# Constant operand rows set in the first stage, first steps loaded in groups, and a hint for TensorE's jump back

## The edit

The four operand tiles move to memory that is held through the earlier stages. GpSimd sets the ones rows and makes the pairwise sums, VectorE sets the zero padding, and SyncE copies the selector, all in the first stage. In the max-plus stage the first units go out as 6 transfers for a group of 8 (then 7) units of an operand, each of 16 partitions, where 2 transfers of 48 partitions a unit stood. GpSimd's loads of its own rows come before its memsets of the output tiles. TensorE's loop gets `hint_back_edge=True`.

```diff
 class Shared (hold_weights)
+        self.ax, self.vx = (ctx.enter_context(self.nc.sbuf_tensor(n, [P, self.D // UNIT, BANK], BF16))
+                            for n in ("ax", "vx"))
+        self.awt = ctx.enter_context(self.nc.sbuf_tensor("awt", [P, 2, UNIT, 2, P], BF16))
+        self.vwt = ctx.enter_context(self.nc.sbuf_tensor("vwt", [P, 2, UNIT // 2, 2, P], BF16))
...
 stage_prepare, SyncE, after its 14 loads
+                sp.wait_ge(wt_pad, 4)
+                for n in range(2):
+                    for g in range(2):
+                        for p0 in (0, HALF):
+                            sp.dma_start(s.awt[p0:p0 + SEL, n, :, g], io["sel"]).then_inc(const_in, 16)
...
 stage_prepare, GpSimd
-                pool.memset(s.wt[:, :, D:D + 1], 0.0).then_inc(w_done, 1)
+                for x in (s.vx, s.ax):
+                    for p0 in (PAD, HALF + PAD):
+                        pool.memset(x[p0:p0 + PAD], 1.0).then_inc(ones_set, 1)
+
+                pool.wait_ge(ones_set, 4)
+                pool.wait_ge(const_in, 8 * 16)
+                for n in range(2):
+                    for g in range(2):
+                        for p0 in (0, HALF):
+                            pool.tensor_tensor(s.vwt[p0:p0 + SEL, n, :, g], s.awt[p0:p0 + SEL, n, 0:UNIT:2, g],
+                                               s.awt[p0:p0 + SEL, n, 1:UNIT:2, g], ALU.add).then_inc(pick_done, 1)
...
 stage_prepare, VectorE, first
+                dve.memset(s.wt[:, :, D:D + 1], 0.0).then_inc(w_done, 1)
+                for w in (s.awt, s.vwt):
+                    for p0 in (PAD, HALF + PAD):
+                        dve.memset(w[p0:p0 + PAD], 0.0).then_inc(wt_pad, 1)
...
 stage_tropical, SyncE
+                def load_first(x, units, begin, width, arrived):
+
+                    u0, u1 = units
+                    k = part_of(u0)
+                    sp.sem_inc(arrived[k], (GROUP[k] - PARTS) * X_IN)
+                    for p0, lo, hi in halves(width):
+                        for m in range(PARTS):
+                            of = s.dxs_d[m, u0 * UNIT:u1 * UNIT, begin + lo:begin + hi]
+                            sp.dma_start(x[p0 + m * UNIT:p0 + (m + 1) * UNIT, u0:u1, 0:hi - lo],
+                                         of.rearrange("(u j) t -> j u t", j=UNIT)).then_inc(arrived[k], 16)
...
-                sp.wait_ge(pad_done, 4)
-                sp.wait_ge(wt_pad, 4)
-                for n in range(2):
-                    for g in range(2):
-                        for p0 in (0, HALF):
-                            sp.dma_start(awt[p0:p0 + SEL, n, :, g], io["sel"]).then_inc(const_in, 16)
                 load_vwt(0)
                 load_awt(0)
-                for u in range(NU - 1):
-                    load_vx(0, u)
-                    load_ax(0, u)
+                for units in ((0, 8), (8, NU - 1)):
+                    load_first(vx, units, v_begin(0), VW, vx_in)
+                    load_first(ax, units, 0, AW, ax_in)
                 sp.wait_ge(room_clear, 4)
...
 stage_tropical, TensorE
-                pe.wait_ge(const_in, 8 * 16)
-                pe.wait_ge(pick_done, 8)
-                pe.wait_ge(pad_done, 4)
...
-                with pe.Fori(0, NC * SPANS) as i:
+                with nc.Fori(0, NC * SPANS, engines=(mybir.EngineType.PE,), hint_back_edge=True) as i:
                     span(i)
```

More of the change, by code:

```diff
@@ L35 @@
 A_WIDE, V_WIDE = 976, 992
+BANK = 512
 def steps(eng, n, body):
@@ L138, in stage_prepare @@
         cut_done = sem("p_cut_s")
+        const_in, ones_set, wt_pad, pick_done = sem("p_const"), sem("p_ones"), sem("p_wt_pad"), sem("p_pick")
         NLOAD = 14
@@ L770, in stage_tropical @@
     NU = D // UNIT
-    BANK = 512
     AW, VW = A_WIDE, V_WIDE
@@ L790, in sem @@
             return ctx.enter_context(nc.semaphore(name))
[L792 to L795, removed]
+        ax, vx, awt, vwt = s.ax, s.vx, s.awt, s.vwt
         row = sb("t_row", [P, XR, VW])
@@ L802, in stage_tropical @@
         vchain = [ctx.enter_context(nc.psum_tensor(f"t_vchain{g}", [P, 2 * BANK], F32)) for g in range(2)]
-        const_in, pad_done, wt_pad, pick_done = sem("t_const"), sem("t_pad"), sem("t_wt_pad"), sem("t_pick")
         ax_in = [sem("t_ax_in0"), sem("t_ax_in1"), sem("t_ax_in2")]
@@ L933, in _ @@
             def _(pool):
[L934 to L939, removed]
                 NL = 2 * D // GR
@@ L949, in _ @@
                 load_rows(1)
+                for x in (*aout, *vout):
+                    pool.memset(x[:], 0.0).then_inc(room_clear, 1)
                 for half in range(2):
@@ L1059, in _ @@
             def _(dve):
[L1060 to L1068, removed]
                 dve.sem_inc(v_maxed, 2 * XR)
```

## What the kernel has to compute

```python
x = x + gnn(layernorm(x), adj, ...)          # first half
xx = layernorm(x)                            # 16384 rows of 256
t = max over d of (xx[:, None, :] + Wt[None, :, :]) + bt     # 16384 x 1024, the max-plus product
cvx = max over 8 lines of (t * slope + offset);  ccv = min over 8 lines
trop = s * cvx + (1 - s) * ccv
fused = g * trop + (1 - g) * gelu(xx @ Wc + bc);  g = sigmoid(xx @ Wg + bg)
x = x + fused @ Wd + bd
```

## Baseline

| | |
|---|---|
| time, median of 3 runs | 14793.03 us (14786.18 to 14797.0) |
| profiled execution | 14784.11 us, span 14781.7 us |
| busy: VectorE, ScalarE, GpSimd, TensorE | 95%, 92%, 75%, 72% |
| VectorE's four memsets in the max-plus stage | 3.47, 3.47, 1.76 and 1.76 us |
| ScalarE's last step of the max-plus stage | starts 12364.2 us |

### Its profile

How to read it: one execution, slowest core, us unless ns; L and a number is a source line. 1 busy time by engine, 2 the same in 40 slices (tenths; PEclk the granted TensorE clock), 3 DMA queues, 4 the chain that set the end, 5 groups by cost and what they waited for, 6 DMA issues and landing times. The chain is left out here.

```text
span 14781.7 us, 234897 instructions
## 1 busy us (share of the span) xinstructions
PE 10611.1 (72%) x53340; PEld 3983.8 (27%) x53340; DVE 14068.9 (95%) x12935; ACT 13556.3 (92%) x15112; POOL 11115.4 (75%) x4680
## 2 busy tenths in 40 slices
PE   8995566666666666666666666666666666999998
PEld 5664111111111111111111111111111112444454
DVE  6774999999999999999999999999999998999998
ACT  3444899999999999999999999999999998999997
POOL 2333999999999999999999999999999980000000
PEclk9996999999999999999999999999999999999999
DMA  1116787888888888888887888888788874111111
GB/s 58 45 45 222 257 276 272 276 272 275 274 270 272 272 274 275 273 275 279 272 275 273 278 270 272 270 275 275 270 275 272 276 268 140 46 54 47 54 49 42
DMA packets 1058791, 3220.76 MB, mean 218 GB/s; under 512 B 116248, under 2 KB 342304, under 8 KB 1055654
## 3 DMA queue, kind: packets, MB, share of 16 engines
q1 hardware_dynamic: 987180, 2784.16, 56.9%
q0 software_dynamic: 70784, 426.00, 7.8%
HBM read 3045.97 MB, written 163.79 MB: 217 GB/s over the span
## 5 line engine op out<-in xcount | busy, mean ns | idle before, releaser
L1051 ACT ACTIVATE t_achain<-t_achain 128x976 f32<-128x976 f32 x12240 | 10736.2, 1254 | 169.0 <-PE t_achain L999 168.9
L1084 DVE SCALAR_TENSOR_TENSOR t_vchain<-t_row,cut,t_vchain 128x992 f32<-128x992 f32 x9144 | 10680.0, 1250 | 103.5 <-PE t_vchain L999 58.5
L999 PE MATMUL t_achain<-t_ax,t_awt 64*128 64x464 bf16 (+1 forms) x24576 | 4778.0, 379 | 3576.3 <-ACT t_achain L1051 3133.7
L967 POOL TENSOR_TENSOR t_grun<-t_grun,t_grow 128x1600 f32<-128x1600 f32 x2040 | 7268.4, 3563 | 6.8
L999 PE MATMUL t_vchain<-t_vx,t_vwt 64*128 64x512 bf16 (+1 forms) x18432 | 3623.5, 375 | 113.3 <-DVE t_vchain L1084 79.4
L999 PEld LDWEIGHTS t_achain<-t_ax,t_awt 64*128 64x128 bf16 x24576 | 1178.7, 93 | 7872.7 <-ACT t_achain L1051 7703.6
L970 POOL TENSOR_SCALAR t_grun<-t_grun,wt 128x1600 f32<-128x1600 f32 x2040 | 3239.2, 1588 | 0.1
L999 PEld LDWEIGHTS t_vchain<-t_vx,t_vwt 64*128 64x128 bf16 x18432 | 909.1, 93 | 1059.3 <-DVE t_vchain L1084 1009.1
L1271 PE MATMUL f_chain<-f_t,f_diag 128*128 128x512 f32 x1536 | 803.1, 649 | 219.1 <-ACT f_chain L1386 186.0
L1373 ACT ACTIVATE f_piece<-f_t,f_rel,coef 128x1024 f32<-128x1024 f32 x768 | 919.2, 1229 | 0.2 <-DVE f_ccv L1488 0.2
L345 POOL TENSOR_TENSOR g_sqa<-g_sq 128x512 f32<-128x512 f32 x32 | 40.6, 1268 | 670.1 <-ACT g_sq L475 670.1
(11 more groups left out here) (129 smaller groups left out, 6713.9 us busy)
## 6 DMA issues: line engine op xcount, KB each, us to landing
t_row<-dx_scratch SPq DMA_DIRECT2D x4608, 496.0 KB, 5.7
t_grow<-dx_scratch POOLq DMA_DIRECT2D x256, 1600.0 KB, 10.8
f_t<-t_scratch SPq DMA_DIRECT2D x128, 512.0 KB, 3.6
t_scratch<-t_vout SPq DMA_DIRECT2D x74, 496.0 KB, 5.1
t_vx<-dxs_scratch SPq DMA_DIRECT2D x591, 48.0 KB
t_vx<-dxs_scratch SPq DMA_DIRECT2D x591, 45.0 KB
dxs_scratch<-n_part SPq DMA_DIRECT2D x96, 256.0 KB, 3.8
t_scratch<-t_aout SPq DMA_DIRECT2D x50, 488.0 KB, 4.6
```

The source lines that it names most:

```text
L967: pool.tensor_tensor(grun[:, f], old, src, ALU.add).then_inc(g_moved, 1)
L999: mm = pe.matmul(chain[:, lo:hi], weights[p0:p0 + HALF], x[p0:p0 + HALF, 0:hi - lo], start=first, stop=True, skip_group_check=True)
L1051: act.activation(achain[g][:, 0:AW], achain[g][:, 0:AW], ACT.Relu).then_inc(a_relued, 1)
L1084: ins = dve.scalar_tensor_tensor(chain, row[:, r], cut, chain, ALU.max, ALU.max)
```

## On the chip

Run time stayed within half a per cent, down by 0.42%.

The changed kernel took 14727.67 us (median of 6, 14719.84 to 14734.51) against 14788.15 us before (median of 6 on the same chips): ratio 0.9958, 95% interval 0.9946 to 0.9971, so 60.5 us or 0.4% faster. The profiled execution's span is 14723.2 us against 14781.7 us.

A forecast was written before the change was run, and what follows sets the result against it. Past the max-plus stage's head, ScalarE and VectorE, both about full, were taken to bound the kernel. Savings of 48 + 10 + 40 less 13 us lost gave 85 us saved: 14,708 us, range 14,665 to 14,755.

The forecast's parts named there:

- The gains: In the max-plus stage: 48 us from its head, 10 from VectorE's rows coming earlier, 40 from the loop hint.
- the price of the first stage: First stage, 41.3 us long, takes the moved memsets, selector copies and sums and ends near 54: 13 us lost.
- The head: Max-plus stage's opening to TensorE's first matmul, 72.9 us: early constants and grouped loads save 42 to 54 us.
- VectorE's rows: Max-plus stage, first steps: rows queued behind the first loads come earlier with grouped issue, saving 5 to 15 us.
- The hint: TensorE's max-plus loop: hides most of 56.3 us in 11 unexplained waits; 40 us counted, zero if it does nothing.

## Looking back

### Why the prediction was right, and which terms were off

The forecast was faster, 14,708 us with a range of 14,665 to 14,755; the kernel took 14727.67 us. Direction and range held, but the saving of 60.5 us was smaller than the 85 forecast, and the place in the range is in part luck, since errors cancelled. The gains came out 20 us larger than forecast, the price of the first stage was 22 us larger (35 in place of 13), and a loss of 25 us in the last stage was not counted at all. With the gains as forecast the kernel would have come out near 14,748 us, just inside the range.

**Main cause of the gain.** ScalarE and VectorE, which are full through the max-plus stage, started earlier and no longer stopped where TensorE's loop jumps back: ScalarE's waits for TensorE fell from 168.9 to 50.2 us. TensorE's first matmul came 23.4 us after the stage's opening in place of 72.9 (49.4 saved), ScalarE's wait before its fifth step of the stage fell from 25.3 to 5.7 us (19.6 saved), and the loop itself took 49.5 us less. Against this stand 35.0 us in the first stage and 24.7 us in the last.

**The head: right.** The forecast was 42 to 54 us for TensorE's earlier start, 42 of them from the constants (memsets and selector copies) that leave its path. With the constants set early but the first steps loaded a unit at a time, TensorE started 34.6 us after the opening: the constants are worth 38.3 us and the groups 11.2 (8 to 11 over the kernels with groups).

**VectorE's rows: too small.** VectorE can't take its first step before rows that SyncE loads behind all first units. I gave 10 us for their coming earlier; it was 19.6, in ScalarE's wait. With the loads a unit at a time, ScalarE's wait went back to 25.9 us and VectorE's first step from 31 to 62 us after the opening. The rows share the queue with those units, and SyncE's issuing of the second groups took 7.5 us where 14 pairs of loads had taken about 21.

**The hint: right in kind, a little small.** TensorE sat 56.3 us in 11 waits that nothing explained, one for each jump back of its loop of 12 rounds, and I counted 40 us of them. Without the hint the changed kernel showed 11 such waits of 58.2 us, its loop took 54 us longer, and the kernel 14773.41 us, so nearly every microsecond of these waits was on the path of ScalarE and VectorE. The Trainium skill, "Runtime: NRT & Kernel Launch", section "Instruction fetch mechanics", says that a taken branch to code outside the window that is loaded costs a fetch before the engine goes on. The 11 waits of up to 7.8 us at 11 jumps agree with it. The hint takes them away; how it does so, no run shows.

**The first stage: the step that failed.** I let GpSimd's work run beside VectorE's and put the stage's end at the end of GpSimd's program, 13 us later. It ended 35.0 us later, and GpSimd, done at 49.0, was idle for the last 27 of its 76.3 us. What I left out is that the two engines did not run side by side: VectorE's eight adds, 2.2 us before, took 25.6 us, and TensorE's transposes, which wait for VectorE, began at 49.1 us in place of 13.3. With one wait that keeps GpSimd back until VectorE has made the differences, the adds took 2.19 us, the transposes began at 20.0, and the stage ended at 65.8 us, with GpSimd's own 45 us of work now behind that wait. About 6.8 us of the delay are VectorE's own memsets, which put its first add from 7.4 to 14.2 us (I had said about 13). The Trainium skill, "SBUF — State Buffer", section "Who interferes with whom", has a port pair that GpSimd shares with VectorE's copies and one-input operations in their two-port modes, held for a whole instruction. The traces agree: one-input adds and copies ended with GpSimd's 6.9 us memsets, while a two-input VectorE operation that began inside such a memset took its usual 3.36 us; the page also says that a GpSimd instruction which only writes does not hold a two-input operation, and that one which reads does. Beside GpSimd's sums, which read, a two-input subtraction took 4.15 us in place of 2.29. That the adds ran in a two-port mode is not shown.

**The last stage: missing.** Its source is unchanged and I counted nothing. It took 24.7 us more, from VectorE's waits in its own loop: the change left VectorE's program seven instructions shorter ahead of that loop, and after each of the five jumps back the second instruction of the body waited 3.6 to 3.9 us. A round took 296.3 us in place of 291.9, and five times 4.4 are 22 us. With seven tiny memsets put in front, which bring the loop back to its old place, the waits were gone, the stage took 2412.0 us in place of 2434.3 (2409.6 before the change), and the kernel 14700.28 us. The hint is not the cause: without it the stage still took 2434.5 us. Why just this place is bad (where blocks of code begin in memory) was not measured. The seven instructions do not bring back the last 2.4 us; that is within what one stage varies between executions here (the unchanged second and third stage took 1382.8 to 1389.0 us).

### What to carry to other kernels

Work that moves to a stage where its engine is idle is not free for that: look at what the other engines do at that moment, and keep GpSimd's memsets away from VectorE's one-input operations that others wait for. Waits on "issue", as many as a large loop has jumps back, are worth a hint when engines that are full stand behind them. After any change that adds or removes instructions, compare the stages that were not touched too: a loop that moved by seven instructions cost 40% as much as the whole change brought.

### What the runs showed of the hardware that I had not expected

- VectorE's adds went at GpSimd's pace, not at a lower speed of their own: eight adds of 0.27 us took 25.57 us beside two memsets of 7.0 us each and several sums of 2.1 us, two of the adds 7.09 us each, the median of the eight 2.27; 32 products of 4.36 us in all took 28.95 us in the kernel where they fell beside GpSimd's work.
- An unchanged loop of VectorE got 22 to 25 us slower or faster in the whole with its place in the program, by one more wait of 3.6 to 3.9 us at each of five jumps, which made a round 4.4 us longer.
